# RWKV block with an FP4 feed-forward: the time-mix on GpSimd in four lead-in steps, and the row planes through another tile

**Profiler page.** One profiled execution on the slowest core, in us unless ns is written; L12 is line 12 of the kernel. 1 busy time (PEld: TensorE's weight loads), 2 busy tenths in 40 slices (PEclk: granted clock), 3 DMA queues, 4 the chain that ended last, 5 costly groups with the idle time before them and its releaser, 6 DMA issues.

```text
span 2267.0 us, 50042 instructions
## 1 busy us (share of the span) xinstructions
PE 2126.6 (94%) x14040; PEld 1371.1 (60%) x14040; DVE 2046.7 (90%) x2984; ACT 1500.0 (66%) x2916; POOL 1238.1 (55%) x1616
## 2 busy tenths in 40 slices
PE   5548999999999999999999999999999999999998
PEld 3236666666666666666666656666666666666654
DVE  8889999898999989898999999999999999999875
ACT  5866776677667767776776677667766766777311
POOL 5545555655555555555555655565555555555431
PEclk8679999999999999999999999999999999999999
DMA  7311233333233322432243223423333332333231
GB/s 246 99 57 30 58 73 73 69 65 74 59 75 73 74 60 55 88 78 54 58 92 66 64 59 73 83 61 64 73 60 72 75 74 59 72 76 68 45 59 45
DMA packets 363697, 162.05 MB, mean 71 GB/s; under 512 B 328176, under 2 KB 328176, under 8 KB 362360
## 3 DMA queue, kind: packets, MB, share of 16 engines
q1 hardware_dynamic: 356448, 158.22, 30.9%
q10 hardware_dynamic: 6944, 0.29, 0.2%
HBM read 63.47 MB, written 16.86 MB: 35 GB/s over the span
## 4 chain that ended last, share of the span: by engine, by line
PE 24%; DVE 19%; ACT 18%; issue 15%; POOL 12%; DMA 7%; ACTq 3%; SPq 1%; DVEq 1%; POOLq 1%
PE bank L1378 18%; ACT mixed L350 7%; POOL mixed L925 5%; DMA fin<-row 4%; DVE mixed L1328 4%; PE bank L1497 4%; ACT before L350 3%; ACT mixed L1023 2%; DVE amax L408 2%; ACTq L350 2%; PE bank L1394 2%; DVE h2l L423 2%; POOL slo L437 2%; POOL x L984 1%; DVE st L276 1%
## 5 line engine op out<-in xcount | busy, mean ns | idle before, releaser
L1378 PE MATMUL bank<-w_gu,xT 128*128 128x352 f16 x5952 | 903.9, 313 | 27.1 <-DMA xT<-row 14.0
L1378 PEld LDWEIGHTS bank<-w_gu,xT 128*128 128x128 f16 x5952 | 580.6, 98 | 350.1 <-DVE h L1322 19.5
L1378 PE MATMUL bank<-mixed,w_pr 128*128 128x256 f16 x4608 | 516.0, 273 | 0.0
L1378 PEld LDWEIGHTS bank<-mixed,w_pr 128*128 128x128 f16 x4608 | 452.3, 98 | 66.4
L1497 PE MATMUL bank<-w_dn,h2T 128*128 128x512 f16 x2112 | 473.9, 381 | 18.6 <-DMA h2T<-h2l 18.6
L1497 PEld LDWEIGHTS bank<-w_dn,h2T 128*128 128x128 f16 x2112 | 204.8, 98 | 264.1 <-DMA h2T<-h2l 33.3
L428 ACT ACTIVATE sq<-h 128x704 bf16<-128x704 f32 x128 | 101.2, 790 | 353.2 <-DVE h L414 353.2
L350 ACT ACTIVATE before<-xa,a_before 128x128 f32<-128x128 f32 x696 | 274.0, 480 | 14.4 <-ACT before L343 12.6
L478 POOL TENSOR_SCALAR st<-st 128x1 f32<-128x1 f32 x128 | 118.3, 924 | 287.4 <-DVE st L474 283.5
L350 ACT ACTIVATE mixed<-xa,a_now 128x128 f32<-128x128 f32 x696 | 273.0, 481 | 0.0
L925 POOL TENSOR_TENSOR mixed<-mixed 128x512 f16<-128x512 f32 x192 | 217.7, 1162 | 4.0 <-ACT mixed L1023 4.0
(11 more groups left out here) (117 smaller groups left out, 3031.3 us busy)
## 6 DMA issues: line engine op xcount, KB each, us to landing
xa<-in_L_attn_x_dram SPq DMA_DIRECT2D x64, 256.0 KB, 2.8
x<-in_L_attn_x_dram SPq DMA_DIRECT2D x64, 256.0 KB, 2.8
out_dram<-x SPq DMA_DIRECT2D x64, 256.0 KB, 2.3
tab<-mod_dram SPq DMA_DIRECT2D x8, 1024.0 KB, 4.6
w_dn<-in_L_wmod_dram SPq DMA_DIRECT2D x4, 1024.0 KB, 7.6
h2T<-h2l SPq DMA_TRANSPOSE x256, 2.7
tab<-in_L_ffn_w_gate_dram SPq DMA_DIRECT2D x11, 256.0 KB, 3.6
tab<-in_L_ffn_w_up_dram SPq DMA_DIRECT2D x11, 256.0 KB, 3.9
```

The lines of the kernel that those rows point to most:

```text
L1378: last = nc.tensor.matmul(out, left[k][a], right[k][b], start=(k == 0 and i == 0), stop=(k == n - 1 and i == 2))
```

**Timings so far.**

| | before |
|---|---|
| median of the runs, us | 2270.77 |
| profiled execution, us | 2268.8 |
| its span, us | 2267.0 |
| TensorE busy | 2126.6 us, 94% |
| VectorE busy | 2046.7 us, 90% |
| ScalarE busy | 1500.0 us, 66% |
| GpSimd busy | 1238.1 us, 55% |
| mean granted TensorE clock | 0.977 |
| the time-mix add, VectorE, line 1328 | 1.75 us in the steps -4 to -1, 2.05 us in a step near 1025 us |

**Task.**

```python
def reference(x, time_decay, time_first, mix_key, mix_value, mix_receptance, Wk, Wv, Wr, Wo, bo, w_gate, w_up, w_down, c, wmod):
    mod = (silu(c) @ wmod).reshape(8, 6, 1, 512)            # sa, ca, ga, sb, cb, gb of each sequence
    ga, gb = (sign(g) * maximum(abs(g), 0.25) for g in (ga, gb))
    h = layernorm(x) * (1 + ca) + sa                        # x is [8, 1024, 512], float32
    shifted = h one token later, zero in front
    k_in, v_in, r_in = (h * m + shifted * (1 - m) for m in (mix_key, mix_value, mix_receptance))   # the time-mix
    k, v, r = k_in @ Wk.T, v_in @ Wv.T, sigmoid(r_in @ Wr.T)
    td = exp(-exp(time_decay))
    for t in range(1024):                                   # per channel
        e = exp(time_first + k[t])
        wkv[t] = (num + e * v[t]) / (den + e)
        num, den = td * num + exp(k[t]) * v[t], td * den + exp(k[t])
    x = x + ga * ((r * wkv) @ Wo.T + bo)
    h = layernorm(x) * (1 + cb) + sb
    def fp4_linear(a, w): return q(a) @ q(w).T              # q: blocks of 16, scale max/6, values 0, .5, 1, 1.5, 2, 3, 4, 6
    return x + gb * fp4_linear(silu(fp4_linear(h, w_gate)) * fp4_linear(h, w_up), w_down)   # 512 -> 1408 -> 512
```

**Patch.** In the steps -4 to -1 (`pool_mixes`) GpSimd adds the time-mix's shares, one input at a time, as the first thing of its step; ScalarE casts each sum ahead of its copy of `th`, and GpSimd takes the remainders right behind. VectorE has no time-mix in these steps; from step 0 on it does the whole as before. In the steps -4 to -2 ScalarE normalises tile `q` ahead of the squares of `w_down`, in step -1 behind the square of the row, and GpSimd's scales of the row come ahead of its norm factors in step -1. In every step from tile 6 on the transposed planes go to the tile of `th` and no longer to that of `fin`: the DMA for them is issued ahead of the first half of the transposes of `h2`, the join is followed at once by the carried column and the first of the `before` shares, then comes the tanh, and then the other two; and VectorE's `fin` no longer waits for the join.

```diff
--- before.py
+++ after.py
@@ -77,7 +77,9 @@
 
         terms = sb("terms", [P, 2, 2, CH], F32)
         ekv, ek = terms[:, :, 0, :], terms[:, :, 1, :]
-        th = sb("th", [P, 2, CH], F32)
+
+        th16 = sb("th16", [P, 2 * H], U16)
+        th = th16[:, :].bitcast(F32).rearrange("p (u n) -> p u n", u=2)
         sums = sb("sums", [P, 2, 2, CH + 1], F32)
         num, den = sums[:, :, 0, :], sums[:, :, 1, :]
         carry = sb("carry", [P, 2, KC], F32)
@@ -92,12 +94,10 @@
         xT = sb("xT", [P, 2, KC, P], F16)
 
         tq = sb("tq", [P, HALF], F32)
-
-        fin16 = sb("fin16", [P, 2 * H], U16)
-        fin = fin16[:, :].bitcast(F32)
+        fin = sb("fin", [P, H], F32)
 
         planes = row16[:, :, :]
-        planes_T = fin16[:, :].rearrange("p (a n) -> p a n", a=2)
+        planes_T = th16[:, :].rearrange("p (a n) -> p a n", a=2)
         sq = sb("sq", [P, HALF], BF16)
         sqx = sb("sqx", [P, H], BF16)
         nq = sb("nq", [P, HALF], F16)
@@ -164,7 +164,7 @@
         dn_t, fin_v, fin_p = sem("dn_t"), sem("fin_v"), sem("fin_p")
 
 
-        PER = {ln1_v: 2, ln1_p: 3, ln1_s: 1, ln1_t: 1, split_s: 1, split_in: 16, hT_s: 25, mix_v: 1, kinh_s: 3, kinl_p: 3,
+        PER = {ln1_v: 2, ln1_p: 3, ln1_s: 1, ln1_t: 1, split_s: 1, split_in: 16, hT_s: 25, mix_v: 3, kinh_s: 3, kinl_p: 3,
                kvr_t: 3, exp_s: 2, cin_p: 2, cout_p: 2, wkv_v: 10, rwh_s: 1, rwl_p: 1,
                o_t: 1, o_v: 4, o_p: 3, o_s: 1, aff_p: 2, bias_p: 1, xq_v: 8, xq_s: 1, xq_p: 3, xt_in: 16,
                gu_t: 4, sg_s: 4, h2_v: 4, hq_v: 16, hq_s: 2, hq_p: 6, ht_in[0]: 32, ht_in[1]: 32, dn_t: 1, fin_v: 1, fin_p: 1}
@@ -250,6 +250,10 @@
         def apart_row(turn):
 
             return ends(later(turn, -1)) and turn[1] % 2 == 1
+
+        def pool_mixes(turn):
+
+            return -4 <= turn[1] < 0
 
         def row_place(turn):
             return last_xT if apart_row(turn) else xT
@@ -891,13 +895,15 @@
                         else:
                             sp.wait_ge(gu_t, nth(sp, gu_t, later(n, -2)))
                         transpose_row()
+                    if runs(q) and by_planes(q):
+
+                        sp.wait_ge(rwh_s, nth(sp, rwh_s, later(g, 3)))
+                        sp.wait_ge(rwl_p, nth(sp, rwl_p, later(g, 3)))
+                        ln1_planes(sp, q)
                     transposes(0, 0, 5)
                     if runs(o):
                         sp.wait_ge(fin_p, nth(sp, fin_p, o))
                         sp.dma_start(tile_of(ot, o), x2[:, o[1] % 4, :]).then_inc(stored[o[1] % 4], 16)
-                    if runs(q) and by_planes(q):
-
-                        ln1_planes(sp, q)
                     transposes(1, 5, IC)
                     if runs(n) and not ends(g):
                         if runs(g):
@@ -931,6 +937,10 @@
                     if j == -4:
 
                         pool.wait_ge(mod_v, AT_MOD)
+                    if pool_mixes(g):
+                        pool.wait_ge(hT_s, nth(pool, hT_s, later(g, 5)))
+                        for m in range(3):
+                            nc.gpsimd.tensor_tensor(now[:, m], now[:, m], before[:, m, :, 0:P], ALU.add).then_inc(mix_v, 1)
                     if runs(p4):
 
                         oc = 2 * (p4[1] % 2)
@@ -948,6 +958,8 @@
                         pool.wait_ge(tab_in, reg(pool, (t + (n2[1] // SEQ + 1)) * 16))
                         nc.gpsimd.tensor_tensor(x2[:, n2[1] % 4, :], x2[:, n2[1] % 4, :], tab[:, 0, :], ALU.add).then_inc(bias_p, 1)
 
+                    if pool_mixes(g):
+                        low_inputs(later(g, 5), (0, 1, 2))
                     if runs(n2) and not runs(g):
 
                         biased_row()
@@ -958,23 +970,30 @@
                         pool.wait_ge(rwh_s, nth(pool, rwh_s, p3))
                         nc.gpsimd.tensor_tensor(rw[:, cp, 1, oc:oc + 2, :], th[:, :, :], rw[:, cp, 0, oc:oc + 2, :],
                                                 ALU.subtract).then_inc(rwl_p, 1)
-                    if runs(q):
-                        ln1_factors(pool, q)
-                    if runs(later(g, 5)):
-                        low_inputs(later(g, 5), (0, 1, 2))
-                    if fills(g):
+                    def down_scales():
                         r = j + 5
                         pool.wait_ge(wd_v, wd_done(r, 1))
                         row_scales(pool, DOWN, wd_p, lambda k: 3 * r + k)
+
+                    if j == -1:
+
+                        pool.wait_ge(xq_v, nth(pool, xq_v, n, 1))
+                        scale_parts(pool, NB, 2, SQ, xq_p, lambda k: count(xq_p, n, k))
+                    if runs(q):
+                        ln1_factors(pool, q)
+                    if j == -5:
+
+                        down_scales()
+                    if runs(later(g, 5)) and not pool_mixes(g):
+                        low_inputs(later(g, 5), (0, 1, 2))
+                    if fills(g) and j > -5:
+                        down_scales()
                     if runs(g):
 
                         pool.wait_ge(hq_v, nth(pool, hq_v, g, 1))
                         if runs(n):
                             pool.wait_ge(xq_v, nth(pool, xq_v, n, 1))
                         scale_parts(pool, NBH + NB if runs(n) else NBH, 1, SQ, hq_p, lambda k: count(hq_p, g, k))
-                    elif runs(n):
-                        pool.wait_ge(xq_v, nth(pool, xq_v, n, 1))
-                        scale_parts(pool, NB, 2, SQ, xq_p, lambda k: count(xq_p, n, k))
                     if runs(n2) and runs(g):
 
                         pool.wait_ge(hq_v, nth(pool, hq_v, g, 8))
@@ -1018,8 +1037,8 @@
                     last = (n[0], n[1] - 2 if n[1] % 2 else n[1] - 3)
                     if past(last):
                         act.wait_ge(kvr_t, nth(act, kvr_t, last))
-                    act.wait_ge(mix_v, nth(act, mix_v, n))
                     for m in inputs:
+                        act.wait_ge(mix_v, nth(act, mix_v, n, m + 1))
                         nc.scalar.copy(kin[:, m, 0, :, at:at + P], now[:, m]).then_inc(kinh_s, 1)
 
                 def silu(g, i):
@@ -1039,6 +1058,8 @@
                     n, n2, p3, p4, n5, q = (later(g, k) for k in (1, 2, 3, 4, 5, 6))
                     if runs(g):
                         silu(g, 0)
+                    if pool_mixes(g):
+                        high_inputs(n5, (0, 1, 2))
                     if runs(p3):
 
                         cp, oc = (p3[1] // 2) % 2, 2 * (p3[1] % 2)
@@ -1060,9 +1081,11 @@
                     if j == -5:
 
                         down_squares()
-                    if runs(n5):
+                    if runs(n5) and not pool_mixes(g):
                         high_inputs(n5, (0, 1, 2))
                     if fills(g) and j > -5:
+
+                        ln1_normal(act, q)
                         down_squares()
                     if runs(g):
                         if ends(g):
@@ -1070,11 +1093,14 @@
                         else:
                             silu(g, 2)
                             square_half(g, 0)
-                    if runs(q):
+                    if runs(q) and (j == -5 or j >= 0):
                         ln1_normal(act, q)
                     if runs(n):
                         act.wait_ge(xq_v, nth(act, xq_v, n, 4))
                         square(sqx[:, :], hx[:, :]).then_inc(xq_s, 1)
+                    if j == -1:
+
+                        ln1_normal(act, q)
                     if runs(g):
                         if ends(g):
                             silu(g, 2)
@@ -1095,6 +1121,10 @@
                         nc.scalar.activation(ek[:, :, :], both(ps_k), ACT.Exp, scale=1.0 / (SX * SW)).then_inc(exp_s, 1)
                     if runs(q) and by_planes(q):
                         ln1_join(act, q)
+
+                        ln1_last(act, q)
+                        ln1_before(act, q, 0)
+                        act.wait_ge(ln1_t, nth(act, ln1_t, q))
                     if j < -1:
                         for m in range(3):
                             ln1_now(act, q, m)
@@ -1103,7 +1133,10 @@
                             act.wait_ge(rwl_p, nth(act, rwl_p, later(p4, -1)))
                         act.wait_ge(kvr_t, nth(act, kvr_t, p4, 3))
                         nc.scalar.activation(th[:, :, :], both(ps_r), ACT.Tanh, scale=0.5 / (SX * SW)).then_inc(exp_s, 1)
-                    if runs(q) and j >= -1:
+                    if runs(q) and by_planes(q):
+                        for m in (1, 2):
+                            ln1_before(act, q, m)
+                    elif runs(q) and j >= -1:
                         ln1_last(act, q)
                         for m in range(3):
                             ln1_before(act, q, m)
@@ -1193,8 +1226,6 @@
                         if past(later(o, -1)):
                             dve.wait_ge(fin_p, nth(dve, fin_p, later(o, -1)))
                         dve.wait_ge(gb_in, (t + (o[1] // SEQ + 1)) * 16)
```

(4 more changed lines are left out.)

**Predicted.** The prediction took TensorE to bound the kernel from about 200 us, and a chain of waits through four engines before that. 2270.8 us less 4 (lead-in) and 2.5 (full steps) gave 2264.3, predicted as 2264 us, range 2252 to 2271.

**Outcome.** Faster: a run takes 1.6% less time than it did.

The changed kernel takes 2234.85 us (median of four runs, 2233.29 to 2235.7 us) against 2270.51 us before (four runs), a ratio of 0.9843 with a 95% interval of 0.9826 to 0.986. That is 35.7 us less; the forecast was 2264 us with a range of 2252 to 2271 us.

A forecast was written before the change was run, and what follows sets the result against it.

The forecast's parts named there:

- The full steps are bound by TensorE, so hardly shortened: Full steps, from about 200 us: TensorE runs almost without a gap, so a step cannot become shorter than its products.
- The join's wait of 1.07 us goes, and ScalarE reaches the next silu about 1 us earlier: Full steps: the earlier DMA removes the join's 1.07 us wait; ScalarE's next silu comes about 1 us earlier, VectorE's product follows.
- a tenth is won, 2.5 us: Full steps: of TensorE's 13.0 us and 13.1 us of waits, only a tenth won, 2.5 us, VectorE being nearly as full.
- The lead-in gives 4 us: Steps -4 to -1: about 2 us in -3, 1 us in -2, 1 us in -1, little in -4; together 4 us.
- its 2 us: Step -3 of the lead-in: expected to become about 2 us shorter.
- The way to a slower kernel: Full steps: planes' DMA ahead of h2T costs TensorE 0.3 us in 58 steps, 17 us, about 2284 us; slower: chance 0.09.

**Why the prediction was wrong.**

The main cause: the full steps were not bound by TensorE alone. The steps were 0.7 us longer in the mean than TensorE's own 31.89 us, and what held them was a loop of waits through the planes' DMA, the transpose of the next tile's row planes (GpSimd's add that completes a finished row, the issue of that row's store, the DMA, ScalarE's join of the planes, its shares and silu, VectorE's time-mix, GpSimd's remainders and scales). The earlier DMA takes the loop almost down to TensorE's own work. With the planes' part of the change alone (the other tile, the earlier DMA, ScalarE's order, no wait of `fin`) the kernel took 2235.5 us against 2267.9 us; with the whole change and only the DMA put back behind the store it took 2269.9 us. That the DMA's place makes the gain is shown by these runs; the other members of the loop are read from the trace. With the DMA only moved from behind the store to just ahead of it the changed kernel took 2235.8 us, and there it still waits for GpSimd's add, as the old tile would ask. No run made that move in the kernel before, so it is open whether the new tile and the lost wait of `fin` were needed.

Point by point:

- *The full steps are bound by TensorE, so hardly shortened.* This is the step that failed. That a step can't become shorter than its products is right, but most steps weren't yet that short. I read it from one step near 1000 us, which is 31.89 us long, and it was one of the 24 of 59 at the floor. The others took up to 34.21 us. The mean was 32.60 us, 41.9 us above the floor over 59 steps, and the page shows none of it: TensorE reads 94% before and 95% after. The Trainium skill, on the page "Perfetto Trace Analysis", section "Identifying the Most-Contended Engine", says that matmul busy time is a poor measure of how close a kernel is to its limit, and names the share of the peak rate and the busy share of the weight loads in its place. Here the first half of that holds, and the weight loads, 60% before and 61% after, would have told as little; the lengths of the steps told it.
- *The join's wait of 1.07 us goes, and ScalarE reaches the next silu about 1 us earlier.* Right, and about in size: ScalarE's idle time ahead of the join, 1.34 us in the mean, is gone, and from the end of the exp to the end of the last share ahead of the silu it takes 12.44 us in the mean instead of 13.65 us.
- *Of TensorE's 26.1 us of waits for the gated product and for h2T (the transposed row of the feed-forward), a tenth is won, 2.5 us* (a tenth is 2.6). This is the term that was mis-sized. TensorE's gate and down products, ahead of which these waits stand, waited 32.6 us (19.5 and 13.1) before and 5.0 us (2.3 and 2.7) after, and the 59 steps lost 34.8 us. I discounted them because VectorE was nearly as full, but VectorE was full and waiting in the same loop: its own idle time ahead of the gated products, put down to ScalarE's silu, fell from 49.6 to 26.1 us over the whole span, in the page of before and of after:

```profile
L1322 DVE SCALAR_TENSOR_TENSOR h<-bank,sg 128x352 f32<-128x352 f32 x256 | 132.3, 518 | 49.7 <-ACT sg L1030 49.6
...
L1353 DVE SCALAR_TENSOR_TENSOR h<-bank,sg 128x352 f32<-128x352 f32 x256 | 132.6, 518 | 26.5 <-ACT sg L1049 26.1
```

- *The lead-in gives 4 us.* Very likely too much. The lead-in's part alone measured 0.9992 of before, with 0.9982 (4 us) to 1.0001, and on top of the planes' part it moved 2235.5 to 2234.9 us. The traces narrow it down: from tile 1's transposes, near 99 us, to tile 0's first gate product it is 102.1 and 102.4 us in the two kernels with the old lead-in, and 100.0 to 100.5 us in the six with the new one, so 2 us were won by there. But from that gate product to the k products of tile 4 it is 19.5 us with the old lead-in and 21.1 to 21.2 us with the new, so only about 0.4 us is left. Tile 5's transposes, in step -1, start at 198.80 us instead of 192.25 us; whether that costs these 1.7 us no run tests. In step -3 it did give its 2 us: from one transposed tile to the next it was 25.83 us and became 23.55 us. In step -2 it gave back 1.6 us (26.49 to 28.12 us). There GpSimd takes the product's remainder behind the time-mix's, from 164.09 us instead of 161.67 us, so TensorE's projection begins at 165.38 us instead of 163.77 us, at a granted clock of 0.50, the 1.2 GHz level, with TensorE idle for 11.4 us before it. It takes 5.12 us (4.93 us before, at a granted clock of 0.53, so the later start is what counts), and the tile's transposes stand behind it, though ScalarE had the tile ready at 167.31 us:

```profile
164.09 1.15 POOL L971 TENSOR_TENSOR rw<-th,rw 128x512 f16<-128x512 f32 x1
...
165.38 5.12 PE L1425 MATMUL bank<-w_pr,rw 128*128 128x512 f16 x12 [11.44 <-POOL rw L971]
...
166.50 0.81 ACT L292 ACTIVATE xa<-xa,st 128x512 f32<-128x512 f32 x1 [6.18 <-POOL st L486]
...
170.34 0.60 PE L331 MATMUL bank<-id,xa 128*128 128x128 f32 x4
```

- *The way to a slower kernel: the planes' DMA ahead of h2T makes TensorE wait* (the 2284 us named for it count the lead-in's 4 us but not the 2.5 us as won). It didn't come. TensorE's wait for h2T fell from 13.1 to 2.6 us. In one step of the changed kernel the first half of h2T is issued until 960.30 us, and TensorE's products with it start at 965.01 us. With the planes' DMA behind that half the kernel took 2236.8 us, so neither order costs anything.

Two further readings of mine fell on the way. I expected the planes' DMA issued behind GpSimd's add of the finished row, but ahead of the store, to lose nearly all of the gain; it kept all but 1 us of it (2235.8 us), since taking 0.56 us off the join's wait took 0.56 us off the mean step, of the 0.7 us that it was too long. And I expected ScalarE's new order (join, first shares, tanh, the other shares) to be worth little: with the old order (join, tanh, all shares) and the early DMA the kernel took 2245.1 us, 10 us more. That order has its worth only once the planes are early, for with the new order and the late DMA the kernel took 2269.9 us. Before, the late join hid the tanh's wait for the r product: from 320 to 2150 us it was 5.6 us in all, and 60.0 us with the DMA early and the old order.

**What to carry to other kernels.**

In a software pipeline with one engine near its limit, list the lengths of all steps and compare their mean with the shortest; one step read as the typical one may be one at the floor. If the mean is above it, follow the chain of waits round one long step until it returns to where it began: what is taken from that loop comes off each step (here 0.56 us for 0.56 us), until the fullest engine's own work is reached, and little beyond. Where one engine issues all DMAs in a fixed order, a transfer that the loop needs belongs ahead of a store that nobody waits for; here that swap alone, on top of the rest of the change, was worth 34 us. Then look again for waits that the old delay had hidden.

**What the runs showed of the hardware.**

- A DMA transpose of 128x1024 16-bit values within SBUF took about 1.23 us to issue and reached its reader 3.05 to 3.1 us from the start of the issue in most steps. With the store ahead of it, it took 4.1 to 4.6 us in 6 of 55 steps of the changed kernel with its DMA late again, and over 3.5 us in 11 of 55 steps of the kernel before; with the store right behind it 1 of 55 was over 3.5 us; but with the store a wait later, 14 of 55 were. What makes these long ones stays open.
- VectorE and GpSimd held each other up in the lead-in. While GpSimd ran its new adds from 183.97 us, VectorE's two products on `th` took

```profile
184.33 1.35 DVE L1392 SCALAR_TENSOR_TENSOR th<-th,terms 128x512 f32<-128x512 f32 x1
185.72 1.55 DVE L1395 TENSOR_TENSOR th<-th,terms 128x512 f32<-128x512 f32 x1
```

  against 0.63 and 0.69 us in a full step. In the same step of the kernel before, which has no such adds, another GpSimd add ran from 183.94 to 185.20 us, and the two products took 1.72 and 0.69 us. The second of GpSimd's three adds ran beside these products and took 1.63 us, where the first took 1.17 us. The Trainium skill, on the page "SBUF — State Buffer", section "SBUF: two separate sides", states that the two engines share one pair of ports, that whichever starts first holds it for its whole instruction, and that this also holds where VectorE reads two inputs from SBUF while GpSimd reads SBUF. These rows agree: both products have two such inputs, and so have the adds. No run here took the adds away with all else the same, so the share of this in the lead-in's lost gain is open.
